# A quantised decoder layer on one core: five of 16 heads keep their exponentials, the exponential's scale comes from a register, and the FFN's rank products run in column groups

## What was changed

- In heads 1, 4, 7, 10 and 13 the score pass writes the exponentials in f32 to `eS` and from there to DRAM (1 MB for a head). The weighting pass loads them into one buffer, `eL`, and ACT scales and rounds them directly to bf16 with a scale for each row (`rq_g`); DVE's scaling of these heads and the second exponential are gone. Their int8 scores are still stored, but not loaded again.
- Both exponentials take their scale from a register of ACT instead of a column of SBUF.
- The two small operations on the row maxima of a pair of heads stand between the first tiles of the next pair (`pair_max`) instead of behind the last tile of their own.
- FFN: the rank products of four steps go to four groups of 32 columns of one bank (`project`), and at the end of a batch one f32 product with `group_sum` adds the groups. The first two hidden steps of the next batch stand ahead of the end of this one. `gel` has four buffers instead of three, `gh` and `gl` have eight.

```diff
+KEPT_ACT = (1, 4, 7, 10, 13)
+KEPT_DVE = ()
+KEPT_E = tuple(sorted(KEPT_ACT + KEPT_DVE))
+NK = len(KEPT_E)
+REDONE = tuple(h for h in range(H) if h not in KEPT_E)
+BY_DVE = tuple(h for h in range(H) if h not in KEPT_ACT)
+ROUND_UP = 128.5 + 2.0 ** -16
...
+    e_scr = scratch("e_scr", (NB * NK, P, NT, T), F32)
...
+        group_sum = sb("group_sum", [P, P], F32)
...
+        eS = cF(F32, 2, NT, T)
...
-            with sp.Fori(0, NB - 1) as b:
+            def store_e(b, par, j):
+                sp.wait_ge(S("sum_done"), b * H + 4 + KEPT_E[j] + 1)
+                hold(sp)
+                k = b * NK + j
+                dst = e_scr[k] if isinstance(b, int) else e_scr[bass.ds(k, 1)].rearrange("a p t j -> p (a t) j")
+                sp.dma_start(dst, eS[:, (par + j) % 2]).then_inc(S(f"kept{(par + j) % 2}"), 16)
+
+            def pairs_dma(b, par):
                 for p in range(PAIRS):
                     store_dq(b, 2 * p)
                     store_dq(b, 2 * p + 1)
-                    load_pair(b + 1, p)
-            for h in range(H):
-                store_dq(NB - 1, h)
+                    if not is_batch(b, NB - 1):
+                        load_pair(b + 1, p)
+                    for j, h in enumerate(KEPT_E):
+                        if h // 2 == p - 1:
+                            store_e(b, par, j)
+            through(sp, pairs_dma)
+            for n in (0, 1):
+                sp.wait_ge(S(f"kept{n}"), 16 + 2 * 8 * NB + 8 * NB * NK)
...
+                n = slot.index(h)
+                user = REDONE.index(slot[n - 1])
+                free = b * (NT * len(REDONE)) + 16 + NT * user + NT - (0 if n else NT * len(REDONE))
+                if not (isinstance(b, int) and free <= 0):
+                    sp.wait_ge(S("eG_done"), free)
+                    hold(sp)
                 src = dq_scr[b * H + h] if isinstance(b, int) else dq_scr[bass.ds(b * H + h, 1)].rearrange("a p t j -> p (a t) j")
                 sp.dma_start(dqG[:, h % 4], src).then_inc(S(f"dqG_in{h % 4}"), 16)
+
+            def load_e(b, j):
+                k = b * NK + j
+                src = e_scr[k] if isinstance(b, int) else e_scr[bass.ds(k, 1)].rearrange("a p t j -> p (a t) j")
+                sp.dma_start(eL, src).then_inc(S("eL_in"), 16)
+
+            def next_e(b, j):
+
...
+                if h in KEPT_ACT:
+                    sp.wait_ge(S("aX_done"), (b * len(KEPT_ACT) + KEPT_ACT.index(h) + 1) * NT)
+                else:
+                    sp.wait_ge(S("aG_done"), 8 + (b * len(BY_DVE) + BY_DVE.index(h) + 1) * NT)
+                hold(sp)
+                if j + 1 < NK:
+                    load_e(b, j + 1)
...
 
             def load_v(b, par):
 
...
+                            load_dq(b, h + 4)
+                    elif more and h + 4 - H in REDONE:
                         load_dq(b + 1, h + 4 - H)
+                    for j, kept in enumerate(KEPT_E):
+                        if h == kept + (0 if kept in KEPT_ACT else 1):
+                            next_e(b, j)
             through(sp, heads_dma)
             barrier(sp, 7)
 
...
+            def hidden(b, par, s):
+                if s == 0:
+                    pe.wait_ge(S("xl_done"), b * KC + 2 * KC)
+                pe.wait_ge(S("gel_done"), b * FC + s + 1)
+                dst = bank[:, 4 + s % 2, :]
+                for k in range(KC):
+                    for n, xx in enumerate((xh, xl)):
+                        mm(dst, Wf[:, k, P * s:P * s + P], xx[:, par, k, :], start=k == 0 and n == 0, stop=False)
+                if s == 0:
+                    pe.wait_ge(S("tS_ready"), b + 1)
+                mm(dst, Bt_f[:, P * s:P * s + P], tS[:, par, :], start=False, stop=True).then_inc(S("fc_mm"), 1)
+
+            def project(b, f):
+                pe.wait_ge(S("gl_done"), b * FC + 4 + f + 1)
+                for n, gg in enumerate((gh, gl)):
+                    for t in range(NT):
+                        if f == 0 and n == 0:
+                            pe.wait_ge(S("out_evac"), b * NT + t + 1)
+                        last = mm(bank[:, t, :], gg[:, f % 8, P * t:P * t + P], Wp[:, f, :],
+                                  start=f == 0 and n == 0, stop=False)
+                if f % 4 == 3:
+                    for n, gg in enumerate((gh, gl)):
+                        for g in range(4):
+                            q, m = slice(32 * g, 32 * g + 32), f - 3 + g
+                            last = mm(bank[q, 6, :], At_p[:, m, q], gg[:, m % 8, :], start=f == 3 and n == 0,
+                                      stop=f == FC - 1 and n == 1)
+                last.then_inc(S("proj_mm"), 1)
+
             def ffn(b, par):
-                pe.wait_ge(S("xl_done"), b * KC + 2 * KC)
-                for s in range(FC + 1):
-                    if s < FC:
-                        pe.wait_ge(S("gel_done"), b * FC + s + 1)
-                        dst = bank[:, 4 + s % 2, :]
-                        for k in range(KC):
-                            for n, xx in enumerate((xh, xl)):
-                                mm(dst, Wf[:, k, P * s:P * s + P], xx[:, par, k, :], start=k == 0 and n == 0, stop=False)
-                        if s == 0:
-                            pe.wait_ge(S("tS_ready"), b + 1)
-                        mm(dst, Bt_f[:, P * s:P * s + P], tS[:, par, :], start=False, stop=True).then_inc(S("fc_mm"), 1)
-                    if s >= 1:
-                        f = s - 1
-                        pe.wait_ge(S("gl_done"), b * FC + 3 + f + 1)
-                        if f == 0:
-                            pe.wait_ge(S("out_evac"), b * NT + NT)
-                        for n, gg in enumerate((gh, gl)):
-                            for t in range(NT):
-                                mm(bank[:, t, :], gg[:, f % 3, P * t:P * t + P], Wp[:, f, :],
-                                   start=f == 0 and n == 0, stop=False)
-                        mm(bank[:, 6, :], At_p[:, f, :], gh[:, f % 3, :], start=f == 0, stop=False)
-                        mm(bank[:, 6, :], At_p[:, f, :], gl[:, f % 3, :], start=False, stop=f == FC - 1
-                           ).then_inc(S("proj_mm"), 1)
-                    if s in NEXT_AT and not is_batch(b, NB - 1):
+                more = not is_batch(b, NB - 1)
+                for s in range(1, FC + 1):
+                    if 2 <= s < FC:
+                        hidden(b, par, s)
+                    project(b, s - 1)
+                    if s in NEXT_AT and more:
                         turn_x2(b + 1, 1 - par, NEXT_AT.index(s))
-                    if s == FC - 1 and not is_batch(b, NB - 1):
+                    if s == FC - 1 and more:
                         ranks(b + 1, 1 - par)
-                pe.wait_ge(S("uS_ready"), b + 1)
+                if more:
+                    hidden(b + 1, 1 - par, 0)
+                pe.wait_ge(S("uS_ready"), 2 * b + 1)
+                mm(bank[:, 6, :], group_sum[:, :], u32, start=True, stop=True).then_inc(S("proj_mm"), 1)
+                if more:
+                    hidden(b + 1, 1 - par, 1)
+                pe.wait_ge(S("uS_ready"), 2 * b + 2)
                 for t in range(NT):
                     mm(bank[:, t, :], uS[:, P * t:P * t + P], Bt_p, start=False, stop=True).then_inc(S("out_mm"), 1)
             pe.wait_ge(S("w_moved_dve"), 9)
             ranks(0, 0)
             pe.wait_ge(S("wo_evac"), NB * NT)
+            for n in (0, 1):
+                hidden(0, 0, n)
             batches_peeled(pe, ffn)
             barrier(pe, 13)
...
+            exp_scale = nc.scalar.alloc_register("exp_scale")
+            nc.scalar.load(exp_scale, scale[0:1, S_DOTS:S_DOTS + 1].bitcast(I32))
+
             def sums(b, par):
                 for h in range(H):
                     act.wait_ge(S("sum_done"), b * H + 4 + h - 1)
                     act.wait_ge(S("negm_ready"), b * H + h + 1)
+                    dst = e_dump[:, NT * (h % 2):NT * (h % 2) + NT]
+                    if h in KEPT_E:
+                        j = KEPT_E.index(h)
+                        dst = eS[:, (par + j) % 2]
+                        act.wait_ge(S(f"kept{(par + j) % 2}"), 2 * 8 * NB + NK * 8 * b - NK * 8 * par + 16 * ((NK * par + j) // 2) + 16)
                     for t in range(NT):
                         c = NT * h + t
-                        last = A(e_dump[:, NT * (h % 2) + t, :], dq8[:, h % 4, t, :], ACT.Exp, bias=negm_b[:, par, c:c + 1],
-                                 scale=scale[:, S_DOTS:S_DOTS + 1], accum_out=sum_b[:, par, c:c + 1])
+                        last = A(dst[:, t, :], dq8[:, h % 4, t, :], ACT.Exp, bias=negm_b[:, par, c:c + 1],
+                                 scale=exp_scale, accum_out=sum_b[:, par, c:c + 1])
                     last.then_inc(S("sum_done"), 1)
             batches(act, sums)
             act.wait_ge(S("rows_kept"), NB)
...
-                    act.wait_ge(S(f"dqG_in{s % 4}"), b * 64 + 16 * (s // 4) + 16)
-                    act.wait_ge(S("aG_done"), b * (H * NT) + NT * s + NT)
```

(180 more changed lines are left out.)

1 line of the change is left out of this document (added).

## The computation

```python
# x: (8, 512, 512); 16 heads of 64; power-of-two scale s from max|x| of the whole tensor
def fq_floor(x):
    s = _pot_scale(x)
    return clip(floor(x / s), -128, 127) * s

# self-attention: all fq_floor scales are over all batches and heads
qkv  = fq_floor(fq_floor(h) @ fq_round(w_qkv))
dots = fq_floor(einsum('bhnd,bhmd->bhnm', q, k) * temp)
attn = fq_floor(softmax(dots, axis=-1))
out  = fq_floor(fq_floor(einsum('bhnm,bhmd->bhnd', attn, v)) @ fq_round(w_out))
x = layernorm(x + out)
x = layernorm(x + cross_attention(x, ctx_768))

# FFN: weights fake-quantised to 8 bits, each product has a rank-16 side branch
def qat_lora_linear(x, W, b, A, B):
    return x @ fake_quant(W).T + b + 2.0 * (x @ A.T) @ B.T
h = gelu(qat_lora_linear(x, W_fc, b_fc, A_fc, B_fc), approximate=False)   # 512 -> 2048
h = qat_lora_linear(h, W_proj, b_proj, A_proj, B_proj)                    # 2048 -> 512
x = layernorm(x + h)
```

## The kernel as it stood

| | us |
|---|---|
| median of 3 runs | 3065.3 (3062.53 to 3066.28) |
| the profiled execution | 3064.36, span 3062.6 |
| score pass, about 704 to 1137 of the span | 433 |
| weighting pass, about 1142 to 1531 | 389 |
| FFN, about 2472 to 3047 | 575 |

### One profiled run, no edit

How to read it: one execution, slowest core, us unless ns; L and a number is a source line. 1 busy time by engine, 2 the same in 40 slices (tenths; PEclk the granted TensorE clock), 3 DMA queues, 4 the chain that set the end, 5 groups by cost and what they waited for, 6 DMA issues and landing times.

```text
span 3062.6 us, 44241 instructions
## 1 busy us (share of the span) xinstructions
PE 2652.0 (87%) x13112; PEld 1025.9 (33%) x13160; DVE 2462.7 (80%) x4238; ACT 1495.8 (49%) x2424; POOL 159.1 (5%) x146
## 2 busy tenths in 40 slices
PE   7999989986777747777678889999999999999997
PEld 4544432221111104444334422222223444444443
DVE  5979869999988979999988588988888755455554
ACT  3320043335999989999822235555556322121121
POOL 0000033320000000000000000111100000000000
PEclk9999999995555559999988989999999999999999
DMA  8563122213333323333214453343455510000000
GB/s 314 180 237 137 62 103 104 96 83 107 124 120 120 124 92 118 111 110 117 69 57 134 165 118 102 106 112 97 115 158 184 205 69 28 28 28 28 28 28 28
DMA packets 197746, 332.84 MB, mean 109 GB/s; under 512 B 32505, under 2 KB 118521, under 8 KB 187249
## 3 DMA queue, kind: packets, MB, share of 16 engines
q1 hardware_dynamic: 193312, 314.51, 31.5%
q10 hardware_dynamic: 4304, 16.78, 1.4%
HBM read 200.70 MB, written 130.51 MB: 108 GB/s over the span
## 4 chain that ended last, share of the span: by engine, by line
PE 50%; issue 30%; DVE 15%; ACT 2%; DMA 1%; DVEq 1%; SPq 0%; ACTq 0%; POOLq 0%; POOL 0%
PE bank L1057 8%; PE bank L1224 7%; PE bank L1213 7%; DVE stats L1486 6%; PE bank L1013 4%; PE bank L1021 4%; PE bank L997 4%; PE bank L1111 3%; DVE arena L1785 2%; PE bank L834 1%; PE bank L841 1%; PE bank L1029 1%; ACT arena L1329 1%; PE bank L972 1%; PE bank L861 1%
## 5 line engine op out<-in xcount | busy, mean ns | idle before, releaser
L1486 DVE TENSOR_REDUCE stats<-bank 128x1024 f32 (+1 forms) x352 | 405.9, 1215 | 44.1 <-PE bank L898 26.8
L1311 ACT ACTIVATE arena<-arena,scale 128x512 bf16<-128x512 int8 x512 | 408.1, 802 | 54.3 <-DVE arena L1730 54.3
L921 PE MATMUL bank<-arena 64*128 64x512 bf16 x512 | 306.4, 605 | 105.7 <-DVE arena L1723 67.3
L1329 ACT ACTIVATE arena<-arena,scale 128x512 f32<-128x512 int8 x512 | 370.3, 802 | 13.3 <-DMA arena<-dq_scr 11.3
L1723 DVE CUSTOM_DVE_ANT_0 arena<-bank,arena,fac 128x512 int8<-128x512 f32 x512 | 349.5, 746 | 23.0 <-PE bank L921 10.3
L1887 DVE TENSOR_REDUCE arena<-bank 128x2 f32<-128x1024 f32 x256 | 312.4, 1223 | 55.6 <-PE bank L1013 39.9
L1393 ACT ACTIVATE arena<-bank 128x1024 f32<-128x1024 f32 x256 | 248.0, 1022 | 190.0 <-PE bank L1029 190.0
L1462 ACT ACTIVATE arena<-bank,bf_s,fac 128x512 f32<-128x512 f32 x128 | 99.5, 778 | 459.2 <-PE bank L1216 459.2
L1299 ACT ACTIVATE arena<-bank,floor_c,fac 128x1024 int8<-128x1024 f32 x96 | 115.5, 1204 | 341.3 <-PE bank L861 290.7
L1057 PE MATMUL bank<-arena 128*32 128x512 f32 x2048 | 270.1, 604 | 0.0
L2056 DVE TENSOR_SCALAR arena<-arena 128x512 f16<-128x512 f32 x128 | 54.6, 427 | 254.4 <-ACT arena L1462 254.4
(11 more groups left out here) (208 smaller groups left out, 3486.2 us busy)
## 6 DMA issues: line engine op xcount, KB each, us to landing
dq_scr<-arena SPq DMA_DIRECT2D x128, 256.0 KB, 2.0
arena<-dq_scr SPq DMA_DIRECT2D x128, 256.0 KB, 2.6
arena<-half_scr SPq DMA_DIRECT2D x256, 128.0 KB, 2.8
qkv_scr<-arena SPq DMA_DIRECT2D x8, 3072.0 KB, 9.7
arena<-in_x SPq DMA_DIRECT2D x16, 1024.0 KB, 8.1
half_scr<-arena SPq DMA_DIRECT2D x32, 512.0 KB, 3.9
arena<-qkv_scr SPq DMA_DIRECT2D x128, 128.0 KB, 2.3
x_scr<-arena SPq DMA_DIRECT2D x16, 1024.0 KB, 6.0
```

What stands on the lines that cost most here:

```text
L921: return mm(dst, qE[r, h // 2, P * t:P * t + P], kE[r, h // 2, :], start=True, stop=True)
L1311: last = A(e_dump[:, NT * (h % 2) + t, :], dq8[:, h % 4, t, :], ACT.Exp, bias=negm_b[:, par, c:c + 1], scale=scale[:, S_DOTS:S_DOTS + 1], ...
L1329: A(eG[:, s % 2, t, :], dqG[:, s % 4, t, :], ACT.Exp, bias=negm_g[:, par, c:c + 1], scale=scale[:, S_DOTS:S_DOTS + 1]).then_inc(S("eG_done ...
L1486: return V.tensor_reduce(dst, src, ax, ALU.max, apply_absolute_value=True)
```

## Expected

Bounds: ACT, then DVE, in the score pass; DVE, then the eL load, in the weighting pass; PE in the FFN. Gains 44 + 35 + 28 - 2 = 105 us gave 2960 us, range 2915 to 3010.

## Measured

New time over old: 0.9697, so faster.

The changed kernel takes 2972.3 us (median of 4 runs, 2968.33 to 2974.68) against 3065.3 us: a ratio of 0.9697, 95% interval 0.968 to 0.9714, or 93 us less. The profiled execution of after has a span of 2966.5 us, 96.1 us shorter than the one of before.

| stretch | before | after | difference |
|---|---|---|---|
| score pass, first to last quantisation on DVE | 406.6 | 368.0 | -38.6 |
| last exponential of the score pass to the first of the weighting pass | 15.3 | 12.5 | -2.8 |
| weighting pass, first exponential to the last copy of an output out of PSUM | 380.0 | 351.6 | -28.4 |
| FFN, first rank product to the end | 590.5 | 567.5 | -23.0 |

What follows compares the result with a forecast made beforehand.

Steps and rivals of the forecast that it cites:

- 44 us off the score pass: Score pass: ACT saves 46 us, then DVE binds at a pace 10% shorter, its waits removed; gain taken as 44 us.
- 35 off the weighting pass: Weighting pass: DVE loses 40 scalings, 51 us, but the eL load limits three heads to 8.2 us; gain taken as 35 us.
- 28 off the FFN: FFN: rank products of 6.8 us a batch become 2.2 plus a 0.5 us f32 sum; about 3.5 us a batch, 28 in all.
- 2 for setting up the matrix that adds the groups: Setting up group_sum was expected to cost about 2 us, subtracted from the summed gains.
- ACT sets the pace and DVE is close behind: Score pass before the change: ACT busy 197 of 200 us and DVE 181, so ACT was taken as the limit.
- The size of the register: Score pass: constant scale instead of an SBUF column, 777 to 687 ns, about 90 ns off each of 512 ACT tiles.
- the 46 us that the register saves on ACT: Score pass: about 90 ns off each of 512 ACT tiles by the register, 46 us of ACT time.
- the load into the one buffer sets the cycle, and that ACT would allow it: Weighting pass: load 4.9, issue 0.5, four ACT tiles at 0.70 make 8.2 us per three heads; shorter exponentials give ACT room.
- the 0.5 us for that in the sum: Weighting pass: estimated time to issue the 1 MB load into eL, part of the 8.2 us cycle.
- 2.2 us a batch for the products in column groups: FFN: 32 f16 column-group products a batch at an estimated 0.07 us each, against 6.8 us for the rank products.
- the end of a batch would gain nothing: FFN: PE now meets the eviction of the outputs at once, so no gain was expected at a batch's end.
- The strongest way to the other side: Weighting pass: f32 loads land after 10.1 us, three heads take 13.4, adding some 145 us, ending at 3140; chance of slower 0.04.

## Looking back

### Why the prediction held, and which of its steps did not

The prediction was 2960 us, within 2915 to 3010, by 44 us off the score pass, 35 off the weighting pass and 28 off the FFN, less 2 for setting up the matrix that adds the groups. Measured were 2972.3 us, with 39, 28 (31 with the start of the pass) and 23 us by the traces. The sum was 12 us too good; two of its reasons were wrong.

**The main cause.** In both attention passes of the kernel before, ACT and DVE were at their limit at once, so the gain comes from pairs of parts, not from one. Score pass, from first to last quantisation: 406.6 us before; 404.9 with the register alone on the kernel before; 407.0 with all of the change but the register; 405.0 with all of it but the move of the small operations on the row maxima; 368.0 with all. Neither the register nor that move shortens the pass by more than 1.7 us without the other, and together they take off 38.6 us. Weighting pass: 380.0 us before, 378.5 with the register alone, 368.2 with the kept heads but no register, 351.6 with both: 1.5 and 11.8 us singly, 28.4 together. Over the whole kernel, taking the register out of the change costs 56 us (3028.4 against 2972.3 us), though putting it alone into the kernel before gains 8.5 (ratio 0.9972, interval 0.996 to 0.9983). The FFN's 23 us are read from the traces; no run took its parts singly.

**Score pass: "ACT sets the pace and DVE is close behind" failed.** I read this from busy shares, 197 us of 200 for ACT and 181 for DVE. DVE was not behind but level: with ACT's tiles shortened from 802 to 706 ns and nothing else, the pace stayed at 246 tiles in 200 us, while ACT was busy for 176 and DVE for 181 us. No engine is full there. What holds DVE is the end of a pair, where a cast waits for the last maximum, a scaling waits for the cast and the next tile stands behind both: 0.78 us added, against 0.20 when they stand between tiles. Of the 0.78, some 0.30 are gaps in which DVE does nothing; with the waits for PE that follow some of them, the ends of 31 pairs make 11 of the 19 idle us. 0.58 us for 64 pairs is 37 us, and with these operations put back behind their pair the kernel took 3008.2 us, 36 more. The prediction did name the waits, but took the 46 us that the register saves on ACT as the gain and their removal as what lets DVE follow; they are one of two equal conditions. The pass still came out near the forecast, since the change has both. The size of the register was right: 90 ns expected, 96 measured. The Trainium skill says in "ScalarE: Activation LUTs", section "What ACT_TABLE_LOAD costs", that an ACTIVATE with constant scale and bias is the shortest and that each column operand adds about 93 ns; the trace agrees, and it shows that the register counts as a constant here.

**Weighting pass: that the load into the one buffer sets the cycle, and that ACT would allow it, failed in its second half.** I expected 8.2 us for three heads by the load, and ACT with room. Three heads take 8.03 us, and ACT fills 7.9 of them: four scalings of the kept head at 0.73 us and eight exponentials at 0.62. The load does end last, but only by some 0.2 us: it lands in 4.8 us and is issued 0.2 us after the scaling that frees the buffer (the 0.5 us for that in the sum stood on no row), while ACT works 5.0 us on the two heads between. ACT waits for it 6.6 us in the whole pass. With three quarters of the load left out the wait was gone, three heads took 7.94 us and the pass fell by 4.7 us: ACT alone sets the cycle then. That ACT's limit, which the sum left out, lies only 0.1 us below the load's, so that the load gave nearly the right time, is luck. What the step overlooked: the kept heads take work from DVE but not from ACT, since scaling a kept tile (803 ns) costs as much as the exponential did, so ACT's saving is all the register's. Without the register ACT was busy for 200 of 200 us and the pass took 368.2 us.

**FFN: right mechanism, two terms too small.** I took 2.2 us a batch for the products in column groups and, from no row, 0.5 us for the f32 sum; they take 32 x 0.077 = 2.5 and 0.86 us. The rank products had cost 32 x 0.21 = 6.8 us, so 3.4 us a batch remain, not 4.1. That the end of a batch would gain nothing held: PE's wait for the ranks fell from 1.5 to 0.6 us, and a new wait for the eviction of the outputs takes 1.0. A batch went from 72.0 to 69.05 us, 23 us in all instead of 28; the last 0.3 us a batch are not accounted for.

**Setting up the matrix of the sum.** The 2 us in the prediction's sum stood on no row. The trace of after shows twelve small operations of some 0.19 us on DVE for it, 2.7 us from the first to the end of the last, before the FFN begins; whether they lengthen the kernel was not tried.

**Not foreseen, small:** the weighting pass starts 2.8 us sooner after the score pass. The int8 scores of the first head are now loaded ahead of the values instead of behind them, which fits: the gap is 12.5 to 12.6 us in every run with the new order of loads and 15.1 with the register alone. The order was not tried by itself.

The strongest way to the other side, that the f32 loads land only after 10.1 us and three heads take 13.4, did not come: they land in 4.8 us, with the DMA queues at 0.59 of their time instead of 0.33 to 0.36.

### What to carry to other kernels

An engine that is 90% busy can be the limit: where its gaps repeat at one place of the program and end with its own earlier instruction, they belong to its pace, and here it helped to put short dependent operations between its long independent ones. Where two engines are level, price a change by pairs of parts, since a part that gains nothing alone can be worth 38 us together with another.

### What the runs showed of the hardware

- An exponential of 128 x 512 on ACT takes 802 ns with scale and bias from SBUF columns and 706 with the scale from a register of ACT; back to back in the weighting pass it goes from 0.72 to 0.62 us of busy time each (370.3 / 512 and 219.4 / 352).
- Writing f32 instead of bf16 costs ACT nothing: 706 ns either way.
- f16 products in four groups of 32 columns, eight in a row, take 0.077 us each, against 0.21 for one over all 128 columns: 2.7 times the rate. "TensorEngine Tiling (Array Packing)" of the Trainium skill gives up to 4 times for such tiles in its section "Theoretical Speedup"; the 2.7 measured here lies below that limit. Inside a run of eight the products start only 0.034 us apart ((0.62 - 0.384) / 7); the time goes at its edges, about 0.31 us from start to start on the way in and again on the way out, against 0.22 between whole products.
- 40 MB of stores in the score pass ran beside the engines' work: in the kernel with the small operations on the row maxima put back, which has these stores too, DVE's score tile took 746 ns by the median (747 before) and ACT's 706, as with the register alone and no such stores. The 40 MB of loads in the weighting pass left ACT's exponential there at 706 ns by the median, against 707 with the register alone and no such loads.
